# Two float16 parts of the first attention's probabilities on VectorE, and a new sequence of the work on all engines

### What does this kernel compute?

```python
x = x + 0.5 * _L0_ffn_ref(_layernorm(x), ...)      # 16 experts, top 2
x = x + _L0_attn_ref(_layernorm(x), ...)           # convolution and state-space mixer
x = x + 0.5 * _L0_ffn_ref(_layernorm(x), ...)
x = x + 0.5 * _L1_ffn_ref(_layernorm(x), ...)      # 8 experts and a shared one
x = x + _L1_attn_ref(_layernorm(x), ...)           # causal attention, below
x = x + 0.5 * _L1_ffn_ref(_layernorm(x), ...)
```

```python
scores = jnp.einsum('bhqd,bhkd->bhqk', q, k) / math.sqrt(Dh)
scores = scores + _alibi_slopes(H)[None, :, None, None] * rel[None, None]
scores = jnp.where(causal, -1e9, scores)
attn = jax.nn.softmax(scores, axis=-1)
out = jnp.einsum('bhqk,bhkd->bhqd', attn, v)
```

### Which lines change?

Units 1 and 4 of the first sequence (`DVE_PHI = [1, 4]`) have one exponential on ScalarE; their float16 part is written by VectorE from `pt`, by a maximum over an axis of one element. Units 2 and 5 of each sequence stay as they are, and so do all units of the second sequence. The whole table `AT` has new keys, which changes the order on every engine, and the unused products are placed anew: 21 early ones instead of 24, 30 late ones instead of 41. Of the table only some attention rows are shown (twelve keys are the units of sequence 0, then of sequence 1; two keys are the two sequences).

```diff
-            "project": [139.42, 171.3],
+            "project": [138.69, 168.42],
...
-            "second": [157.0, 161.26, 164.74, 165.07, 167.35, 169.56, 188.57, 191.61, 195.59, 195.92, 198.79, 200.92],
-            "exp": [157.99, 162.25, 165.36, 167.2, 169.31, 171.15, 189.56, 192.6, 196.23, 198.07, 200.43, 202.27],
-            "exphi": [160.19, 163.17, 166.28, 168.39, 170.23, 172.07, 190.48, 193.52, 197.15, 199.51, 201.35, 203.68],
-            "plo": [161.26, 164.24, 167.35, 169.46, 171.54, 175.16, 191.55, 194.75, 198.93, 200.58, 202.66, 204.75],
-            "pv": [163.44, 166.42, 168.62, 172.61, 173.72, 176.43, 196.91, 197.52, 200.31, 203.1, 205.39, 206.02],
+            "second": [155.27, 159.53, 162.16, 162.49, 165.89, 167.23, 185.43, 188.47, 191.95, 193.6, 195.81, 197.33],
+            "exp": [156.26, 160.52, 162.62, 165.24, 167.35, 168.27, 186.42, 189.46, 192.81, 194.65, 196.98, 198.82],
+            "exphi": [158.46, 161.59, 163.54, 166.16, 168.42, 169.19, 187.34, 190.38, 193.73, 195.57, 197.9, 200.23],
+            "plo": [159.53, 162.86, 164.94, 167.23, 169.69, 171.91, 188.41, 191.61, 195.79, 196.93, 199.01, 201.3],
+            "pv": [163.28, 165.03, 170.06, 171.11, 171.86, 173.18, 193.93, 194.54, 198.19, 200.12, 202.05, 202.66],
...
         DVE_PLO = [q * NU + n for q in range(NSEQ) for n in (2, 5)]
-        DVE_PHI = []
-
-        IDLE_EARLY = [(8.708, 2), (11.383, 6), (12.603, 4), (14.198, 12)]
-        IDLE_LATE = [(151.948, 2), (153.348, 3), (158.883, 7), (163.443, 2), (165.518, 2), (169.563, 3), (173.723, 9), (179.463, 4),
-                     (181.808, 3), (183.558, 4), (185.908, 2)]
+        DVE_PHI = [1, 4]
+
+        IDLE_EARLY = [(8.098, 4), (9.643, 3), (11.843, 7), (14.258, 7)]
+        IDLE_LATE = [(153.858, 2), (157.808, 4), (160.398, 3), (162.498, 1), (163.283, 4), (165.898, 1), (171.868, 2), (176.213, 4),
+                     (178.558, 3), (180.308, 4), (182.768, 2)]
...
@@ high_probabilities
                         if n >= PRING:
                             dve.wait_ge(S["pv_done"], n - PRING + 1)
-                        dve.tensor_copy(phi[:, n % PRING, :], pt[:, n % PTRING, :]).then_inc(S["phi_dve"], 1)
+                        dve.tensor_reduce(phi[:, n % PRING, :], pt[:, n % PTRING, :].unsqueeze(2), AX, ALU.max).then_inc(S["phi_dve"], 1)
```

More of the change, by code:

```diff
@@ L346, in build @@
         AT = {
[L347 to L374, removed]
[9 rows of a table removed]
-            "act": [10.55, 12.35, 18.99, 20.74, 22.76, 25.93, 37.32, 39.47, 41.27, 44.03, 49.73, 54.76, 78.1, 80.92, 84.0, 90.35, 91.89,
[11 rows of a table removed]
-            "hhi": [19.48, 20.21, 22.23, 26.2, 28.72, 33.01, 40.74, 42.03, 44.52, 53.56, 58.27, 58.8, 84.49, 85.87, 87.33, 92.65, 95.3,
[3 rows of a table removed]
@@ L400, in build @@
-            "hlo": [20.16, 21.28, 23.07, 26.88, 31.2, 34.08, 41.9, 43.02, 45.2, 55.61, 58.95, 60.07, 85.17, 86.55, 88.01, 93.33, 95.98,
[3 rows of a table removed]
-            "down": [22.14, 23.72, 33.9, 34.56, 35.44, 36.1, 42.68, 48.3, 49.46, 58.06, 59.72, 60.57, 86.37, 88.14, 88.8, 94.22, 97.14,
[3 rows of a table removed]
-            "fsum": [36.66, 61.29, 98.51, 113.68],
-            "v": {10: 51.66, 11: 55.18, 42: 189.57, 43: 193.3, 44: 196.86, 45: 200.07, 46: 203.94},
-            "gate": {24: 115.76, 25: 117.68, 26: 119.6, 27: 121.86, 28: 123.63, 29: 126.61, 30: 128.7, 31: 131.09, 32: 132.8, 33: 135.07,
[3 rows of a table removed]
@@ L414, in build @@
[L414 to L422, removed]
-            "mxc": [45.02, 68.56],
-            "xcb": [47.86, 71.4],
-            "xv": [48.81, 72.14],
-            "mcum": [48.96, 71.27],
-            "ed": [51.5, 71.88],
@@ L428, in build @@
-            "mg": [50.78, 72.02],
-            "gm": [52.27, 73.44],
-            "goff": [54.09, 73.9],
-            "trid": [49.61, 50.68, 71.27, 72.34],
-            "seg": [51.6, 53.12, 73.58, 74.59],
-            "decay": [53.07, 54.27, 74.66, 75.67],
-            "mt": [53.96, 55.52, 75.63, 77.19],
-            "mu2": [54.86, 75.45],
-            "gelu": [56.5, 76.33],
-            "myd": [56.26, 77.93],
-            "xsd": [51.75, 73.58],
-            "myoff": [55.63, 77.43],
-            "hm": [58.44, 79.96],
@@ L441, in build @@
-            "hstats": [60.19, 82.17],
-            "hrstd": [62.34, 83.36],
-            "hn": [63.68, 84.49],
-            "hnT": [64.46, 85.27],
-            "hnTc": [65.58, 86.4],
-            "my": [66.21, 87.03],
-            "madd": [67.33, 88.15],
-            "bias": [137.15, 166.32],
-            "project": [139.42, 171.3],
-            "values": [143.15, 169.23],
-            "vcopy": [143.71, 172.99],
-            "vlo": [144.66, 174.05],
-            "rope": [140.96, 172.84],
-            "sum": [142.3, 174.55],
@@ L455, in build @@
-            "qkhi": [143.04, 175.29],
-            "qklo": [144.05, 176.3],
-            "spread0": [141.39, 173.22],
-            "spread1": [145.55, 177.04],
-            "shi": [145.99, 177.48],
-            "slo": [146.87, 178.58],
-            "qcopy": [147.53, 179.24],
-            "kcopy": [147.97, 179.68],
-            "first": [149.23, 150.09, 151.61, 155.15, 155.48, 158.02, 180.94, 181.8, 183.55, 186.72, 187.05, 190.09],
-            "reduce": [150.25, 151.39, 153.89, 155.61, 156.75, 159.01, 182.29, 183.43, 185.46, 187.29, 188.43, 191.08],
@@ L470, in build @@
-            "negate": [153.14, 160.68, 184.71, 192.35],
-            "maxT": [153.34, 162.12, 184.91, 193.28],
-            "maxcopy": [154.46, 164.09, 186.03, 194.44],
-            "norm": [177.25, 206.84],
-            "heads": [178.36, 207.95],
-            "oTa": [178.84, 208.9],
-            "mixed": [179.46, 209.49],
-            "add": [180.82, 210.45],
+            "whi": [5.2, 8.86, 14.1, 15.71, 16.7, 17.38],
+            "wlo": [7.04, 9.55, 15.2, 17.55, 19.77, 24.43],
+            "rhi": [7.94],
@@ new lines, in build @@
+            "rlo": [8.2],
+            "mixhi": [29.24],
+            "mixlo": [30.59],
+            "tap": [27.45, 29.44, 31.54, 34.31],
+            "taphi": [29.74, 31.65, 33.95, 36.97],
+            "taplo": [32.18, 32.66, 34.47, 43.56],
+            "rate": [39.58],
+            "latehi": [38.5, 43.06, 45.02, 48.23, 52.77, 58.64, 60.26, 61.88, 65.89],
+            "latelo": [42.26, 46.58, 48.27, 54.38, 59.73, 63.73, 69.68, 76.22, 105.78],
+            "weights_hi": [33.0],
+            "weights_lo": [35.42],
@@ new lines, in build @@
+            "stats": [4.9, 11.0, 37.78, 61.41, 67.87, 88.41, 98.91, 113.98, 133.4, 160.55, 178.04, 208.02],
+            "rstd": [6.04, 12.14, 38.91, 63.06, 69.01, 89.55, 100.04, 115.43, 134.67, 161.69, 179.17, 209.16],
+            "shift": [6.79, 12.95, 40.2, 63.81, 70.24, 90.3, 100.8, 116.18, 135.42, 163.23, 181.32, 210.16],
+            "xn": [7.16, 13.32, 40.99, 64.19, 70.62, 90.68, 101.17, 116.73, 136.16, 164.46, 181.69, 210.65],
+            "T": [8.1, 14.26, 42.02, 65.12, 71.54, 91.6, 102.1, 120.43, 137.12, 165.64, 182.76, 211.61],
@@ new lines, in build @@
+            "xhi": [8.6, 14.95, 42.79, 65.62, 72.04, 92.1, 102.97, 122.72, 137.62, 167.08, 183.26, 212.11],
+            "xlo": [9.03, 16.81, 43.22, 66.04, 73.14, 92.54, 103.44, 123.5, 138.05, 167.51, 183.69, 212.54],
+            "logits": [9.49, 21.21, 73.61, 93.06, 106.42, 125.3, 191.67, 213.22],
+            "top": [10.16, 26.04, 74.0, 93.48, 107.26, 126.06, 192.06, 213.61],
+            "pow": [11.14, 27.02, 74.98, 94.47, 109.62, 127.62, 194.81, 215.74],
+            "index": [12.0, 27.03, 74.99, 94.66, 109.15, 128.19, 193.6, 215.68],
@@ new lines, in build @@
+            "weights": [13.2, 28.59, 77.16, 95.96, 111.05, 130.28, 198.7, 219.26],
+            "parts": [16.2, 32.18, 79.3, 98.1],
+            "gatesT": [17.65, 34.19, 80.75, 99.69],
[9 rows of a table added]
+            "act": [10.53, 15.22, 19.9, 21.65, 24.16, 25.81, 37.97, 39.97, 41.77, 44.53, 51.61, 55.26, 78.79, 81.76, 84.94, 88.6, 90.14,
[11 rows of a table added]
+            "hhi": [20.39, 21.12, 22.53, 24.65, 28.71, 34.32, 40.46, 42.26, 49.7, 54.73, 57.3, 58.32, 84.41, 86.66, 87.78, 91.46, 93.61,
[3 rows of a table added]
+            "hlo": [21.06, 22.18, 23.31, 25.43, 29.39, 34.79, 41.14, 43.86, 52.69, 55.98, 57.98, 59.1, 85.09, 87.34, 90.22, 92.14, 95.14,
[3 rows of a table added]
@@ new lines, in build @@
+            "down": [22.39, 24.59, 25.8, 26.46, 33.53, 36.75, 43.15, 57.43, 58.09, 58.74, 59.4, 60.06, 85.94, 90.8, 92.08, 94.71, 96.03,
[3 rows of a table added]
+            "fsum": [37.31, 60.94, 97.96, 113.51],
+            "v": {10: 52.26, 11: 55.68, 42: 186.7, 43: 190.27, 44: 192.99, 45: 197.14, 46: 200.55},
+            "gate": {24: 115.58, 25: 117.5, 26: 119.34, 27: 121.57, 28: 123.84, 29: 125.53, 30: 127.66, 31: 129.75, 32: 132.74, 33: 135.01,
[3 rows of a table added]
+            "mbias": [52.01, 73.41],
+            "mdt": [43.81, 66.51],
@@ new lines, in build @@
+            "dts": [44.2, 66.9],
+            "mpow": [44.98, 67.39],
```

(60 more changed lines are left out.)

### Where does the old version spend its time?

The page is one execution under the profiler, slowest core; times in us unless marked ns, Lnnn a source line. Parts: engine busy times, 40 slices in busy tenths (PEclk is TensorE's granted clock), DMA queues, the critical chain, the costliest instruction groups (busy, mean ns, idle before and its releaser), DMA issues.

```text
span 252.1 us, 6513 instructions; the slowest of 8 cores (248.7 to 252.1 us)
## 1 busy us (share of the span) xinstructions
PE 229.0 (91%) x2477; PEld 173.9 (69%) x2477; DVE 178.6 (71%) x536; ACT 150.5 (60%) x258; POOL 134.1 (53%) x148
## 2 busy tenths in 40 slices
PE   6797999998398879989999999998999999999993
PEld 2456667977285757759898788555575587889892
DVE  2597976586557877887867867983177888777763
ACT  3375356999736745375665546349802599964550
POOL 3134544998964154557656553326601087966462
PEclk9999999999859999999999999999599999999999
DMA  6997796000000005000000000000000000000000
GB/s 160 275 360 163 174 297 254 3 1 0 1 3 0 0 3 168 3 0 4 0 4 3 0 3 0 3 3 1 3 3 0 3 0 4 3 4 3 20 0 23
DMA packets 7022, 12.28 MB, mean 49 GB/s; under 512 B 2256, under 2 KB 5072, under 8 KB 6480
## 3 DMA queue, kind: packets, MB, share of 16 engines
q1 hardware_dynamic: 6128, 10.48, 14.2%
q10 hardware_dynamic: 864, 1.40, 2.2%
HBM read 11.61 MB, written 0.26 MB: 47 GB/s over the span
## 4 chain that ended last, share of the span: by engine, by line
PE 49%; DVE 22%; ACT 10%; issue 7%; DVEq 5%; POOL 3%; DMA 3%; SPq 0%; ACTq 0%; POOLq 0%
PE set L1390 18%; PE bO L1443 10%; DVE work_mem L1093 3%; DVEq L921 3%; DVE stage_mem L1273 3%; DMA ident<-ident_dram 3%; PE set L1327 2%; PE set L1343 2%; PE set L1319 2%; DVE work_mem L1112 2%; DVE x L1141 2%; PE bT L1662 2%; PE set L1465 2%; PE set L1578 1%; DVE req L1068 1%
## 5 line engine op out<-in xcount | busy, mean ns | idle before, releaser
L663 POOL TENSOR_TENSOR work_mem<-work_mem 128x512 f16<-128x512 f32 (+1 forms) x60 | 68.0, 1137 | 49.7 <-ACT work_mem L822 49.2
L822 ACT ACTIVATE work_mem<-work_mem 128x512 f16<-128x512 f32 (+1 forms) x60 | 36.7, 616 | 32.1 <-DVE work_mem L1093 24.5
L813 ACT ACTIVATE work_mem<-set 128x512 f32<-128x512 f32 (+1 forms) x60 | 34.6, 576 | 21.0 <-PE set L1390 13.3
L1093 DVE TENSOR_TENSOR work_mem<-work_mem,set 128x512 f32<-128x512 f32 (+1 forms) x53 | 35.5, 670 | 14.4 <-PE set L1390 7.0
L1443 PE MATMUL bO<-w2F1hi,work_mem 128*128 128x128 f16 x288 | 27.9, 219 | 1.5 <-DVE x L1141 1.4
L728 POOL TENSOR_TENSOR seq_mem<-work_mem,seq_mem 128x1024 f16<-128x1024 f32 x8 | 17.0, 2132 | 17.4 <-ACT seq_mem L903 15.1
L631 POOL TENSOR_TENSOR rstd<-vpe,neghalf 128x2 f32<-128x2 f32 x12 | 8.5, 708 | 26.6 <-DVE vpe L981 26.6
L1443 PEld LDWEIGHTS bO<-w2F1hi,work_mem 128*128 128x128 f16 x288 | 19.9, 98 | 3.2 <-DVE x L1141 2.1
L1141 DVE SCALAR_TENSOR_TENSOR x<-bO,rgate,x 128x128 f32<-128x128 f32 x64 | 19.3, 344 | 2.5 <-PE bO L1443 2.2
L1112 DVE TENSOR_TENSOR work_mem<-work_mem,set 128x512 f32<-128x512 f32 (+1 forms) x24 | 15.3, 639 | 3.2 <-PE set L1425 2.3
L1443 PE MATMUL bO<-w2F0hi,work_mem 128*128 128x128 f16 x176 | 16.4, 219 | 0.7 <-POOL work_mem L663 0.6
(11 more groups left out here) (261 smaller groups left out, 583.4 us busy)
## 6 DMA issues: line engine op xcount, KB each, us to landing
conv_mem<-convw_dram SPq DMA_DIRECT2D x1, 2304.0 KB, 16.5
stage_mem<-w1g_dram SPq DMA_DIRECT2D x1, 1152.0 KB, 10.1
stage_mem<-w1u_dram SPq DMA_DIRECT2D x1, 1152.0 KB, 12.8
stage_mem<-w_dram SPq DMA_DIRECT2D x1, 1152.0 KB, 15.5
conv_mem<-spreadm_dram SPq DMA_DIRECT2D x1, 512.0 KB, 3.7
stage_mem<-w1g_dram SPq DMA_DIRECT2D x1, 448.0 KB, 9.9
stage_mem<-w_dram ACTq DMA_DIRECT2D x1, 448.0 KB, 11.1
stage_mem<-w1u_dram SPq DMA_DIRECT2D x1, 448.0 KB, 11.2
```

The lines of the kernel that those rows point to most:

```text
L663: pool.tensor_tensor(ehh[1][:, g % HHDEEP, 0:w], eh[:, g % HDEEP, 0:w], ehh[0][:, g % HHDEEP, 0:w], ALU.subtract)\
L813: act.activation(eact[:, g % 2, 0:st.width], gate_bank[:, 0:st.width], func, scale=scale).then_inc(S["e_act_ready"], 1)
L822: act.activation(ehh[0][:, g % HHDEEP, 0:w], eh[:, g % HDEEP, 0:w], ACT.Copy).then_inc(S["e_hhi_ready"], 1)
L1093: return dve.tensor_tensor(dst, act_of(g), up, ALU.mult)
```

### How long did it take before?

| | before |
|---|---|
| time, median of 3 runs | 254.99 us (254.14 to 255.72) |
| the profiled execution's own time | 254.14 us |
| its span on the slowest core | 252.1 us (cores: 248.7 to 252.1) |
| granted TensorE clock, cores | 0.971 to 0.983 of full |
| TensorE busy | 229.0 us (91%) |
| VectorE busy | 178.6 us (71%) |
| ScalarE busy | 150.5 us (60%) |
| GpSimd busy | 134.1 us (53%) |

### What was predicted before the run?

The first sequence's attention was taken as bound by latency. Up to 2.1 us from ScalarE and about 1.5 from fillers, less 0.5 and about 1.0, made some 2.1 us: 252.9 us, range 250.2 to 256.3.

### Did it help?

Faster: a run takes 3.5% less time than it did.

The kernel after takes 246.08 us (median of 4 runs, 245.67 to 246.18) against 255.14 us before (median of 4 runs, 254.14 to 255.72): ratio 0.9646, 95% interval [0.9613, 0.9679]. That is 9.1 us faster, where 2.1 us were forecast.

What follows compares the result with a forecast made beforehand.

Steps and rivals of the forecast that it cites:

- what the new order makes wait elsewhere: Outside the first sequence's attention: a loss of about 1.0 us, subtracted from the gains.
- this stretch of latency: First sequence's attention, around 158 to 183 us: the change acts here, bound by latency though TensorE is most occupied.
- the last experts only shift: Last 40 us of the kernel: the experts are TensorE-bound and only move in time.
- up to 2.1 us from ScalarE: First attention: two of six ScalarE passes of 1.05 us removed, score banks free about 1.0 us earlier each.
- later high parts: First attention: VectorE reductions taken as 1.22 us make each moved high part ready some 0.2 us later; 0.5 us subtracted.
- eleven of them, 0.39 us each: Late filler products, 30 instead of 41: 4.3 us of TensorE, seven in the chain with 1.51 us; gain about 1.5.
- The rival with the clock: Fewer fillers prolong TensorE's half clock, VectorE's queue delays maxima: 258 us; slower by over 1% given 0.16.

### Why was the prediction wrong?

**The main cause.** The kernel got 9.1 us faster (255.14 to 246.08 us, ratio 0.9646), and most of this comes from the new order of the work on all engines, with its unused products, not from the two exponentials that the change names: with both exponentials put back on ScalarE and all else new the kernel took 248.11 us (ratio 0.9735), so some 7 of the 9 us were still there. The order acts all along the program. The keys of the first attention are copied 5.3 us earlier (151.3 in place of 156.6 us, medians of the cores). With the new order only up to the row statistics that precede this attention and everything from there on as before, the kernel took 250.14 us (ratio 0.9799); with the old order up to there and all of the new from there on, 249.67 us (0.978). Each half is worth about 2%, and neither is the whole.

**The step that failed** is the one that priced the rest of the order. The prediction added up the attention alone, and for all other places it took a single term, "about 1.0 for what the new order makes wait elsewhere", as a loss. It said that this stretch of latency between 158 and 183 us is where the change acts and that the last experts only shift, while the diff gave every piece of every engine a new key. The term had the wrong sign: the parts outside the attention gave 5.3 us before it and another 0.8 us from the second attention's sum to the end, and cost 0.3 us in the second attention. The range, down to 250.2 us, had no case for a gain outside the attention, and so missed the time by 4 us.

The page before hinted that the rest of the program had room. TensorE was busy 3 tenths in the slice from 63 us, ScalarE 9 tenths in the three slices ahead of it, and the chain of waits spent 22% of the span on VectorE. The two rows of the page, busy tenths in 40 slices of 6.3 us:

```profile
PE   6797999998398879989999999998999999999993
ACT  3375356999736745375665546349802599964550
```

On a core that is at half clock in the mixers' stretch only, the kernel before shows for 57 to 71 and 95 to 112 us (core 4; start:end, length, busy PE, PEld, DVE, ACT, POOL):

```profile
57.00:71.00 14.00, 9.84 (x83) 7.96 (x81) 8.02 (x26) 11.07 (x18) 12.71 (x11) 0.83 0.00 1
...
95.00:112.00 17.00, 15.03 (x144) 11.00 (x142) 13.25 (x47) 9.69 (x21) 8.12 (x13) 1.00 0.21 63
```

and the kernel after on another such core (core 5):

```profile
57.00:71.00 14.00, 11.10 (x103) 9.46 (x103) 8.12 (x32) 10.14 (x16) 9.22 (x9) 0.76 0.01 2
95.00:112.00 17.00, 15.62 (x177) 12.89 (x176) 13.34 (x48) 8.80 (x19) 10.74 (x14) 1.00 0.05 20
```

TensorE starts 20 matmuls more in the first stretch (103 for 83) and 33 more in the second, although the first has a lower clock. GpSimd's 12.71 us become 9.22: of four splits of late weights (the second layer's expert weights, taken apart into float16 high and low parts) two have left this stretch. This room is filled only in part, and which pieces ahead of the attention carry how much is known for one kind only. With the keys of these splits put back in the new order the kernel took 248.16 us, 2.1 us more. ScalarE runs without a gap up to the mixer's gelu, and a pair of passes of 1.5 us stood ahead of it again, as before the change; another pair stood ahead of the mixer's input, where neither kernel has it. So some 1.4 us of the gain are the splits', and the rest of the 5.3 us stays open: the experts' pieces, the mixer's and the routing's were not tried one by one.

**The exponentials: right in size, wrong in what they hang on.** Forecast were up to 2.1 us from ScalarE less 0.5 us for later high parts. Putting both exponentials back in the new order cost 2.0 us (248.11 us; the attention 32.8 for 30.8 us on a core at full clock). But moving them alone, in the old order, gave nothing (ratio 0.9996, interval 0.996 to 1.0031). As the timeline has it, ScalarE's next piece there waited 0.96 us for a row shift that stood behind the 1.22 us reduction on VectorE, and the last low part started 26.8 us after the copy of the keys as before, behind other work on VectorE. So the term of 2.1 us belongs to the edit and the order together.

**The unused products.** Forecast was that eleven of them, 0.39 us each, would give 1.5 us. With eleven put back the first attention took 1.3 us longer on a core at full clock (32.1 for 30.8 us), so the term was nearly right there. In the time of the slowest core it was 0.3 us (246.39 us) or, by the ratios to the kernel before (0.9698 for 0.9646), 1.3 us with overlapping intervals. With the eleven no core fell to half clock in the attention of the profiled execution, and without them three of eight did, at a price of 1.5 to 2.5 us each.

**The rival with the clock did not come about.** Fewer products were to leave TensorE at half clock for longer, up to 258 us. In this attention three cores of eight have a half-clock stretch in either trace, and it costs them 2.2 to 2.6 us before, 1.5 to 2.5 after. The count of unused products alone doesn't decide it: 41 of them went with three cores in the kernel before, with seven where the reductions were moved alone, and with none in the new order. On all cores that are read here the granted clock is 1.0 or 0.5 of full at each moment, never between. The Trainium skill, TensorE: Matmul & The Clock Gate, section "What's actually happening", has two states, 2.4 and 1.2 GHz, and these are the two levels here.

**The attention as a whole** gave 1.7 us on a core at full clock (32.5 to 30.8), close to the 2.1 us forecast. That is luck in part. The two terms measured above make 3.3 us (2.0 and 1.3), so by this estimate the rest of its new order costs some 1.6 us inside it. The kernel with both exponentials back points the same way: its attention took 32.8 us, 0.3 us more than before, with eleven unused products fewer.

### What carries over to other kernels?

Where a change moves one operation and also re-sorts the whole program, price the order first: compare the same points of the work stage by stage, and take each stage with an idle TensorE as room that an order may fill. Moving work from a full engine to an idle one pays only if the piece that follows on the full engine isn't waiting for something that now stands behind the moved work; look at that piece's releaser. Put a piece back alone only after looking at what it then stands in front of: old keys in a new order can make a sequence that neither kernel has. Preparations that may stand anywhere (weights for a later layer) belong behind the pieces of the current chain on an engine that has no gaps.

### What did the runs show of the hardware?

A VectorE subtraction with two SBUF inputs (L1293) and passes of GpSimd held each other up. In the attention after, on core 5, it overlaps GpSimd's low part (L728) and bias sum (L717):

```profile
166.56 2.13 POOL L728 TENSOR_TENSOR seq_mem<-work_mem,seq_mem 128x1024 f16<-128x1024 f32 x1 [0.42 <-DVE seq_mem L1283]
...
167.96 1.81 DVE L1293 TENSOR_TENSOR seq_mem<-work_mem,seq_mem 128x1024 f16<-128x1024 f32 x1 [0.84 <-ACT seq_mem L903]
168.83 1.52 POOL L717 TENSOR_TENSOR x<-x,obias 128x256 f32<-128x256 f32 x1
...
170.59 2.13 POOL L728 TENSOR_TENSOR seq_mem<-work_mem,seq_mem 128x1024 f16<-128x1024 f32 x1 [0.24 <-ACT seq_mem L903]
...
171.73 1.22 DVE L1283 TENSOR_REDUCE seq_mem<-work_mem 128x1024 f16<-128x1024 f32 x1 [0.49 <-ACT work_mem L899]
```

The subtraction takes 1.81 us where 1.22 us is its time alone, and the bias sum 1.52 us (1.51 to 1.53 on all eight cores) where it took 0.73 us before. VectorE's began 0.73 us before GpSimd's low part (L728) ended at 168.69 us and took 0.59 us more than alone; GpSimd's sum in turn ended 0.58 us after VectorE's subtraction did. Other overlaps give the same: with eleven more unused products the subtraction began 0.43 us before the low part ended and took 0.29 us more, and in the kernel before (second attention, core 5) it began 0.85 us before another GpSimd pass (L663) ended and took 0.71 us more. The delay is the overlap less 0.14 us each time. The Trainium skill, SBUF — State Buffer, section "SBUF: two separate sides", calls the pair of ports that the two engines share an exclusive lock, held for a whole instruction and, against a GpSimd operation that reads SBUF, taken by a VectorE operation with two SBUF inputs; these times agree with it to 0.14 us. The moved high part has one input and showed no such delay: it took 1.21 us beside GpSimd's 0.71 us power (at 165.43 us), and 1.22 us where 0.99 us of it lay beside a low part (171.73 us above). The Trainium skill, VectorE: DVE Perf Modes, section "The perf-mode tier table", says that a reduction has only the slowest rate, and 1.21 us for 1024 float32 values is the time of the other slow passes of that size here (1.22 us for L1273 and L1293).
